# Two gathers in flight instead of three in a graph aggregation; token lists made in the experts' rounds, and a threshold search of two bits per round

## What was changed

At most two gathers are on their way in the aggregation instead of three. The threshold search takes 15 rounds of two bits: a round compares with three candidates at once, and the number of candidates that hold is the pair of bits. Only the first three lists are made ahead of the experts; each further one is made in the round of the expert three before it, its products between two blocks of that expert's second product. The choice and the experts become one stage, whose first weights are loaded at the start of the choice. The separate blocks for the lists, shown in the kernel above, are removed.

```diff
-IN_FLIGHT = 3
+IN_FLIGHT = 2
...
+        at_least = sb("at_least", [P, 3, E0, NT], F32)
+        count = sb("count", [P, 3, E0], F32)
+        flag = sb("flag", [P, 3, E0], F32)
+        digit = sb("digit", [P, E0], F32)
+        step_bits = sb("step_bits", [P, 15, 3], I32)
...
+            @block.sync
+            def _(sp):
+                w1, w2, b1, b2 = k.chosen_weights
+                sp.dma_start(b1[:, :, :], I["L0_ffn_b1T"]).then_inc(k.b_loaded, 16)
+                for u in range(2):
+                    sp.dma_start(w1[:, u, :, :], I["L0_ffn_w1"].rearrange("e (c p) n -> e p c n", p=P)[u]).then_inc(k.w_loaded[u], 16)
+                    sp.dma_start(w2[:, u, :, :], I["L0_ffn_w2"].rearrange("e (c p) n -> e p c n", p=P)[u]).then_inc(k.w_loaded[u], 16)
+                    sp.dma_start(b2[:, u, :], I["L0_ffn_b2"][u].partition_broadcast(P)).then_inc(k.w_loaded[u], 16)
...
-                per = 6
-                with dve.Fori(0, 30) as b:
+                pairs = k.bits[:, :].rearrange("p (r b) -> p r b", b=2)
+                v.tensor_copy(step_bits[:, :, 0], pairs[:, :, 1])
+                v.tensor_copy(step_bits[:, :, 1], pairs[:, :, 0])
+                chain(v.tensor_tensor(step_bits[:, :, 2], pairs[:, :, 0], pairs[:, :, 1], ALU.bitwise_or))
+
+                per = 7
+                with dve.Fori(0, 15) as b:
                     chain.enter(b, per)
-                    bit = k.bits[:, bass.ds(b, 1)].to_broadcast([P, E0])
-                    chain(v.tensor_tensor(cand[:, :], thr[:, :], bit, ALU.bitwise_or))
-                    chain(v.tensor_tensor(at_least[:, :, :], aff[:, :, :], bcast_last(cand[:, :].bitcast(F32), NT), ALU.is_ge))
-                    chain(v.tensor_reduce(count[:, :], at_least[:, :, :], AX, ALU.add))
+                    bits = step_bits[:, bass.ds(b, 1), :].rearrange("p a d -> p (a d)")
+                    low = step_bits[:, bass.ds(b, 1), 0:1].rearrange("p a d -> p (a d)").to_broadcast([P, E0])
+                    chain(v.tensor_tensor(cand[:, :, :], thr[:, :].unsqueeze(1).to_broadcast([P, 3, E0]), bcast_last(bits, E0), ALU.bitwise_or))
+                    chain(v.tensor_tensor(at_least[:, :, :, :], aff[:, :, :].unsqueeze(1).to_broadcast([P, 3, E0, NT]),
+                                          bcast_last(cand[:, :, :].bitcast(F32), NT), ALU.is_ge))
+                    chain(v.tensor_reduce(count[:, :, :], at_least[:, :, :, :], AX, ALU.add))
                     dve.sem_inc(to_pe, 1)
                     dve.wait_ge(from_pe, b + 1)
-                    chain(v.tensor_scalar(flag[:, :], k.ps[0][:, 0:E0], float(CAP), None, ALU.is_ge))
-                    chain(v.tensor_tensor(bit_set[:, :], flag[:, :], bit, ALU.mult))
+                    chain(v.tensor_scalar(flag[:, :, :], k.ps[0][:, 0:3 * E0].rearrange("p (d e) -> p d e", d=3), float(CAP), None, ALU.is_ge))
+                    chain(v.tensor_reduce(digit[:, :], flag[:, :, :].rearrange("p d e -> p e d"), AX, ALU.add))
+                    chain(v.tensor_tensor(bit_set[:, :], digit[:, :], low, ALU.mult))
                     chain(v.tensor_tensor(thr[:, :], thr[:, :], bit_set[:, :], ALU.bitwise_or))
-                chain.leave(30)
+                chain.leave(15)
...
-                with pe.Fori(0, 30) as b:
+                with pe.Fori(0, 15) as b:
                     pe.wait_ge(to_pe, b + 1)
-                    nc.tensor.matmul(k.ps[0][:, 0:E0], k.ones[:, :], count[:, :], start=True, stop=True).then_inc(from_pe, 1)
-                pe.wait_ge(to_pe, 31)
+                    nc.tensor.matmul(k.ps[0][:, 0:3 * E0], k.ones[:, :], count[:, :, :].rearrange("p d e -> p (d e)"), start=True, stop=True).then_inc(from_pe, 1)
...
-        with nc.Block() as block:
-            @block.vector
-            def _(dve):
-                v = nc.vector
...
-                with sp.Fori(0, ER) as i:
+                with sp.Fori(0, ER - 1) as i:
...
+                def place_list(n, b):
+                    at = k.place[:, :, :].rearrange("p e t -> p (e t)")[:, bass.ds(n * NT, NT)]
+                    v.tensor_tensor(placed[:, b], bcast_last(at, PQ), k.iota_bf[:, 0:PQ].unsqueeze(1).to_broadcast([P, NT, PQ]),
+                                    ALU.is_equal).then_inc(placed_ready, 1)
+
+                def read_list(n, b):
+                    dve.wait_ge(list_copied, n + 1)
+                    at = bass.ds(n * Q0, Q0)
+                    v.tensor_tensor(part[:, 1, :], listed[:, b, :, 4], listed[:, b, :, 3], ALU.add)
+                    chain(v.scalar_tensor_tensor(part[:, 0, :], listed[:, b, :, 1], float(P), listed[:, b, :, 0], ALU.mult, ALU.add))
+                    v.tensor_tensor(gates[:, at], part[:, 1, :], listed[:, b, :, 2], ALU.add)
+                    chain(v.tensor_copy(tokens[:, at], part[:, 0, :]))
+
+                def body(i, lists, last):
                     for u in range(U):
                         e = i * U + u
+                        if u < lists:
+                            dve.wait_ge(list_summed, e + (AHEAD0 - 1))
+                            place_list(e + AHEAD0, (u + AHEAD0) % 2)
                         dve.wait_ge(added_all, i * U + (u + 1))
                         v.tensor_copy(add_tok[:, u, :], tokens[:, bass.ds(e * Q0, Q0)]).then_inc(add_tok_ready, 1)
                         dve.wait_ge(w_loaded[u], i * 48 + 48)
                         for q in range(Q0):
-                            dve.wait_ge(y_ready, i * (U * Q0) + (u * Q0 + q + 1 + U * Q0))
+                            dve.wait_ge(y_ready, i * (U * Q0) + (u * Q0 + q + 1))
                             if q == 0 and not last:
                                 v.tensor_copy(gather_tok[:, u, :], tokens[:, bass.ds(e * Q0 + U * Q0, Q0)]).then_inc(gather_tok_ready, 1)
                             chain(v.tensor_tensor(y[:, u, q, :], k.ps[4 + q][0:PQ, :], b2[0:PQ, u, :], ALU.add))
                             v.tensor_scalar(y[:, u, q, :], y[:, u, q, :], gate_col(e, q), None, ALU.mult).then_inc(y_done, 1)
-                with dve.Fori(0, ER - 1) as i:
-                    chain.enter(i, U * Q0)
-                    body(i, False)
-                chain.leave(ER - 1)
-                body(ER - 1, True)
+                        if u < lists:
+                            read_list(e + AHEAD0, AHEAD0 + u)
+
+                dve.sem_inc(added_all, U)
+                dve.sem_inc(y_done, U * Q0)
+                place_list(0, 0)
+                place_list(1, 1)
+                read_list(0, 0)
+                v.tensor_copy(gather_tok[:, 0, :], tokens[:, 0:Q0]).then_inc(gather_tok_ready, 1)
+                dve.wait_ge(list_summed, 1)
+                place_list(2, 0)
+                read_list(1, 1)
+                v.tensor_copy(gather_tok[:, 1, :], tokens[:, Q0:2 * Q0]).then_inc(gather_tok_ready, 1)
+                read_list(2, 2)
+                with dve.Fori(0, LISTING) as i:
+                    chain.enter(i, U * Q0 + U * 2)
+                    body(i, U, False)
+                chain.leave(LISTING)
+                body(LISTING, 1, False)
+                body(ER - 1, 0, True)
...
+                def take_list(n, bank, b):
+                    act.wait_ge(list_summed, n + 1)
+                    nc.scalar.copy(listed[:, b, :, :].rearrange("p q f -> p (q f)"), k.ps[bank][0:PQ, 0:Q0 * 5]).then_inc(list_copied, 1)
+
+                def body(i, lists, last):
                     for u in range(U):
                         for f in range(F):
                             act.wait_ge(h_ready, i * (U * F) + (u * F + f + 1))
                             nc.scalar.activation(h_t[:, f, :], k.ps[f][:, 0:CAP], ACT.Gelu_apprx_tanh, bias=b1_col(i * U + u, f)).then_inc(h_done, 1)
                         if not (last and u == U - 1):
                             take(i * U + (u + 1))
-                act.wait_ge(b_loaded, 16)
+                        if u < lists:
+                            take_list(i * U + (u + AHEAD0), 0, AHEAD0 + u)
+
+                for n in range(AHEAD0):
+                    take_list(n, n, n)
...
+                def sum_list(n, bank, b):
+                    pe.wait_ge(placed_ready, n + 1)
+                    for t in range(NT):
+                        mm = nc.tensor.matmul(k.ps[bank][0:PQ, 0:Q0 * 5], placed[:, b, t, :],
+                                              k.by_quarter[:, bass.ds(n, 1), t, :, :].rearrange("p a q f -> p (a q f)"),
+                                              start=(t == 0), stop=(t == NT - 1))
+                    mm.then_inc(list_summed, 1)
+
+                def body(i, lists, last):
                     for u in range(U):
                         pe.wait_ge(w_loaded[u], i * 48 + 48)
                         pe.wait_ge(xg_t_ready, i * (U * Q0) + (u * Q0 + Q0))
+                        if not last:
...
+                            if q == 1 and u < lists:
+                                pe.wait_ge(xg_t_ready, i * (U * Q0) + (u * Q0 + Q0 + 1))
```

(120 more changed lines are left out.)

## The program it belongs to

```python
# both graph layers, without the scores
msg = h_src * alpha[:, :, None]                    # h_src = h[src]: 60000 gathered rows
out = segment_sum(msg, dst)

# first expert layer: 16 experts, k = 3750 // 16 * 2 = 468 tokens each
logits = jnp.einsum('bsd,de->bse', x, gate_weight)
affinity = jax.nn.softmax(logits, axis=-1).transpose(0, 2, 1)
gating, index = jax.lax.top_k(affinity, k)         # of each expert, its 468 best tokens
x_in = jnp.take_along_axis(x[:, None, :, :], index[..., None], axis=2)
h = jax.nn.gelu(jnp.einsum('bekd,edh->bekh', x_in, w1) + b1[None, :, None, :])
x_e = jnp.einsum('bekh,ehd->bekd', h, w2) + b2[None, :, None, :]
weighted = gating[..., None] * x_e
out = out.at[batch, index].add(weighted)
```

## The kernel as it stood

| what | value |
|---|---|
| time of the kernel, median of 3 runs | 4374.17 us (4364.17 to 4391.36) |
| the profiled execution, its time and its span | 4357.82 us, 4356.1 us |
| DVE, PE, POOL busy in the span | 55%, 72%, 36% |
| aggregation of layer 0, 900 to 1100 us: PE, DVE, POOL busy, of 200 us | 148.8, 112.2, 103.7 us; granted PE clock 0.86; 144 GB/s |
| gathers of both aggregations | 940, 947 ns of POOL each |
| one round of the threshold search | 3.32 us (starts of one compare and the next, 1702.01 and 1705.33) |
| token lists, 1830 to 1900 us: PE, DVE busy, of 70 us | 63.8, 58.3 us; granted PE clock 0.50 |
| experts, 1925 to 2150 us: PE, DVE busy, of 225 us | 225.0, 39.3 us; granted PE clock 1.00 |

### Its profile

How to read it: one execution, slowest core, us unless ns; L and a number is a source line. 1 busy time by engine, 2 the same in 40 slices (tenths; PEclk the granted TensorE clock), 3 DMA queues, 4 the chain that set the end, 5 groups by cost and what they waited for, 6 DMA issues and landing times. The chain is left out here.

```text
span 4356.1 us, 56555 instructions
## 1 busy us (share of the span) xinstructions
PE 3123.3 (72%) x12336; PEld 2047.2 (47%) x12337; DVE 2375.0 (55%) x4106; ACT 932.9 (21%) x2417; POOL 1579.3 (36%) x1595
## 2 busy tenths in 40 slices
PE   6777557777777784389997797827777777556990
PEld 2344345555556453264443344425555555444660
DVE  5468755555556786741111414565555555785444
ACT  2000022222222561011111210012222222341210
POOL 1646045555554000013332166125555555101215
PEclk9889778888898885569998898958988889757995
DMA  4226145555454111035554535225555555215336
GB/s 143 56 76 116 73 126 150 148 148 143 140 149 136 54 66 44 0 93 152 147 150 111 133 86 134 76 73 148 152 147 141 147 144 145 72 57 173 121 120 222
DMA packets 330649, 513.26 MB, mean 118 GB/s; under 512 B 172484, under 2 KB 177860, under 8 KB 329744
## 3 DMA queue, kind: packets, MB, share of 16 engines
q0 software_dynamic: 113824, 311.79, 26.8%
q1 hardware_dynamic: 92720, 194.54, 13.0%
q10 hardware_dynamic: 123840, 3.94, 1.6%
HBM read 423.20 MB, written 86.92 MB: 117 GB/s over the span
## 5 line engine op out<-in xcount | busy, mean ns | idle before, releaser
L898 POOL DMA_INDIRECT aggregate_zg<-z_rows,src_groups x940 | 890.6, 947 | 1050.9 <-SPq L906 475.7
L965 PE MATMUL bank<-aggregate_msg,aggregate_onehot 128*128 128x260 f32 x2816 | 815.8, 442 | 112.5 <-DVE aggregate_msg L932 82.1
L965 PEld LDWEIGHTS bank<-aggregate_msg,aggregate_onehot 128*128 128x128 f32 x2816 | 578.0, 216 | 219.0 <-issue 128.6
L932 DVE TENSOR_TENSOR aggregate_msg<-aggregate_zg,bank 128x1024 f32<-128x1024 f32 x528 | 639.8, 1212 | 10.4 <-SPq L911 5.8
L862 ACT COPY acc<-bank x530 | 313.9, 592 | 1212.0 <-PE bank L952 598.3
L927 DVE TENSOR_SCALAR aggregate_onehot<-bank,step_base,dst_groups 128x128 f32<-128x128 f32 x704 | 256.5, 406 | 471.2 <-remote 274.7
L369 POOL DMA_INDIRECT front_d<-src_scores,src_chunks x320 | 321.4, 1004 | 262.6 <-DMA src_scores<-s_src 91.6
L952 PE MATMUL bank<-zero_bf 128*128 128x2 bf16 x1060 | 120.9, 170 | 301.0 <-ACT acc L862 238.8
L952 PEld LDWEIGHTS bank<-zero_bf 128*128 128x128 bf16 x1060 | 110.4, 104 | 435.7 <-issue 371.0
L1619 POOL DMA_INDIRECT exp_xg<-hn_rows,exp_gather_tok x64 | 66.6, 1041 | 662.3 <-DVE exp_gather_tok L1643 497.9
L965 PE MATMUL bank<-aggregate_msg,s_src 128*128 128x260 f32 x704 | 237.0, 467 | 54.3 <-DVE aggregate_msg L932 48.0
(11 more groups left out here) (373 smaller groups left out, 4291.2 us busy)
## 6 DMA issues: line engine op xcount, KB each, us to landing
exp_w<-in_L_ffn_w SPq DMA_DIRECT2D x32, 1024.0 KB
slot_out<-exp_y SPq DMA_DIRECT2D x66, 256.0 KB
z_rows<-front_z SPq DMA_DIRECT2D x60, 256.0 KB
hn_rows<-fin_xn SPq DMA_DIRECT2D x20, 768.0 KB, 3.4
aggregate_zg<-z_rows,src_groups POOLq DMA_INDIRECT x940
front_early<-src_key SPq DMA_DIRECT2D x16, 640.0 KB
front_early<-src_tile SPq DMA_DIRECT2D x16, 640.0 KB
front_edge<-src_key SPq DMA_DIRECT2D x16, 640.0 KB
```

The costliest lines, as they stand in the source:

```text
L898: pool.indirect_dma_start(zg[:, r, j, :], None, k.z_rows[:, :], bass.IndirectOffsetOnAxis(k.src_groups[:, n:n + 1], 0)).then_inc(gathered[ ...
L932: v.tensor_tensor(msg[:, m, :, 0:HD].rearrange("p u (h d) -> p u h d", d=DH), z, bcast_last(scale[n % COEF].rearrange("p (u h) -> p u h", ...
L965: nc.tensor.matmul(k.banks[:, bank(t, half), 0:HW].rearrange("p a n -> p (a n)"), lanes_of(n % OS, j), msg[:, m, j * 2 + half, :], start=F ...
```

## Measured

Run time went up by 3.1%.

The changed kernel takes 4528.8 us (median of 10 runs, 4494.25 to 4540.1), the kernel before, in the same rounds, 4389.06 us: ratio 1.0311, 95% interval 1.0278 to 1.0345, slower. The profiled execution took 4527.29 us, its span 4525.6 us.

What follows compares the result with a forecast made beforehand. It took the aggregation's row supply to become nearly binding but still sufficient, and PE to be always busy in the experts' rounds. Terms -10 - 14 - 70 + 39 gave -55 us, from 4374 to 4319 us, range 4245 to 4400.

Steps and rivals of the forecast that it cites:

- the supply of rows: In the aggregation, two gathers on their way give one each 1.75 us, 822 us for 470, under 837; 5 us gained per layer.
- The premise on traffic: In the aggregation, gathers may lengthen ScalarE's 234.7 us of remote waits; less traffic could gain some 15 us a layer at most.
- The threshold search: In the threshold search, 15 rounds of about 5.75 us replace 30 of 3.32 us: 86 instead of 100 us, 14 saved.
- The early start of the experts: Ahead of the experts, the first expert product can start some 23 us after the first list placement: about 70 us saved.
- The lists in the experts' rounds: In the experts' rounds, PE is always busy, so 13 lists' products add about 3 us each, 39 us in all.
- The way to slower: In both aggregations, gathers take 4.1 us, one each 2.05 us: each grows some 127 us, total 4583 us; chance of slower 0.16.

## Review

### Why the prediction was wrong

**The main cause.** The kernel became 3.1% slower because at most two gathers on their way, instead of three, deliver the rows too slowly. A pair of gathers takes 4.1 us, so 470 take 960 us, and each of the two aggregations lasts as long as its gathers: 959 and 957 us, where it lasted 850 and 855 us with three on their way. Setting that limit to two in the kernel before, with nothing else changed, made it 209 us slower (a single run of 4612.9 us against 4403.9 us); setting it back to three in the changed kernel left a kernel 1.5% faster than the one before (4341.3 against 4403.9 us).

**The step that failed: the supply of rows.** The prediction took 3.5 us from the issue of a gather to its landing, halved it to 1.75 us for one of two on their way, and got 822 us for 470, below the 837 us in which they were issued. The flight was read about right: the first gather of a group takes 3.3 us, with one on its way or with two. What the prediction put at nothing is the time between the landing and the start of the next gather. It is 0.26 us where the gather has one wait, and 0.74 us for the first gather of a group, which waits for a free slot and for a landing. The cycle is flight plus start, 3.37 + 0.74 = 4.11 us, and the supply 2.05 us for a gather, over the pace of 1.81 us at which the aggregation used the rows before. That turned a gain of 5 us per aggregation into a loss of 102 to 110. With two on their way still, but the wait for a slot only in each fourth group, the cycle was 3.60 us in the groups without that wait and 4.11 us in those with it (medians of one trace), and the aggregations took 886 and 888 us, on a chip with a higher granted clock.

On the flight, the Trainium skill, "DMA: Bandwidth & Descriptors", section "Anatomy of one DMA — SWDGE (gpsimd) path", fits a DMA issued by GpSimd with about 2.0 us plus the bytes at 436 GB/s, an estimate of 2.6 us for 256 KB. The traces measure 3.3 us from the start of the issue, 0.7 us more, and that is what counts in the cycle; from the end of the 0.95 us issue instruction it is 2.4 us, near the estimate.

**The trace before showed it.** Near the start of the first aggregation, three gathers were on their way and POOL did not yet stand waiting for a slot. The timeline of POOL before:

```profile
586.19 0.95 POOL L898 DMA_INDIRECT aggregate_zg<-z_rows,src_groups  x1 [0.30 <-issue]
587.50 0.95 POOL L898 DMA_INDIRECT aggregate_zg<-z_rows,src_groups  x1 [0.36 <-issue]
589.01 0.95 POOL L898 DMA_INDIRECT aggregate_zg<-z_rows,src_groups  x1 [0.56 <-issue]
590.57 0.95 POOL L898 DMA_INDIRECT aggregate_zg<-z_rows,src_groups  x1 [0.61 <-issue]
...
607.56 0.94 POOL L898 DMA_INDIRECT aggregate_zg<-z_rows,src_groups  x1 [0.72 <-issue]
```

The gather at 590.57 waits for that of 586.19, a cycle of 4.4 us. From 587.50 to 607.56 us there are 14 intervals, 1.43 us each, so 4.3 us for three. A cycle read there and halved gives about 2.1 us; the prediction took instead the one gather, at 573.16 us, that started after only 0.30 us of idle time, and that showed only the flight.

**The premise on traffic failed too.** In the kernel before, between 600 and 1400 us of the span, ScalarE loses 234.7 us in waits that the trace puts down to "remote", an update for which it finds no instruction of this core. With less traffic of gathers they were to become shorter. In the changed kernel they were 263.5 us with three on their way and 260.6 us with four, so a fourth gather did not lengthen them. With two they vanished, but VectorE then waited 305.9 us for rows, so nothing came back. What these waits are stays open: ScalarE and VectorE wait there for the semaphore that TensorE's products raise, and in the trace before both go on at nearly the same time (919.94 and 919.74 us); that TensorE ran behind the ends that the trace models is argued from that, not shown.

**The other terms.** The threshold search was right: a round of two bits takes 5.69 us (5.75 forecast), and 14.2 us are saved (14 forecast). The early start of the experts was right: 69.3 us (70 forecast). The lists in the experts' rounds cost 20.1 us and not 39: between the experts' products, at full granted clock, a list's 30 products take 1.76 us, not 3, so 13 lists add 22.9 us. They took 3.98 us in the kernel before, where the granted clock was 0.50, but 3.17 us ahead of the experts in the changed kernel at 0.51, so the clock alone is not shown to make the difference. These parts together gain 63 us, more than the forecast 45.

**The way to slower** was named, with the right number: 4.1 us for a cycle of two. It had no row behind it, and it was described as a longer flight; the flight that the cycle hangs on stayed at 3.3 us, and the rest of the cycle is the start after the landing, so the number was right by luck as far as the mechanism goes. With the measured terms the sum is 4389 + 212 - 14 - 69 + 20 = 4538 us, against 4528.8 measured.

### What to carry to other kernels

The pace of a bounded number of DMAs is the number on their way divided by the whole cycle, from issue to issue: the flight and the start after the landing. A second wait in front of the DMA belongs to that start; here it added 0.48 us. Read it where the limit binds (successive issues that wait for landings), not from a flight, and compare it with the pace of the consumer; a wait for free slots in the trace tells that there is slack, not how much a smaller limit leaves. Here the slack was spent between three and two: 4.3 us for three is 1.43 us each, 4.1 us for two is 2.05, and the consumer needs 1.81.

### What the runs showed of the hardware

- The first gather of a pair, 128 rows of 2 KB, lands 3.3 us after the start of its issue whether one or two are on their way: the second costs the first nothing. The second lands after 3.5 us (205 gathers), against 3.3 us alone.
- A gather with one wait starts 0.26 us after the landing that it waits for, one behind two waits 0.74 us after. In one trace, with the second wait taken away from three of four groups, the cycle of two on their way was 3.60 us without it and 4.11 us with it.
- A list's 30 small products take 3.17 us ahead of the experts, at a granted clock of 0.51, and 1.76 us between two blocks of large products at a granted clock of 1.00; in the kernel before, ahead of the experts, they took 3.98 us at 0.50.
